# Candidate attention with separable scores: batches laid over sixteen partitions each, maxima by block transposes, and users by four column quarters of TensorE

**Trace summary.** The page is one execution under the profiler, slowest core; times in us unless marked ns, Lnnn a source line. Parts: engine busy times, 40 slices in busy tenths (PEclk is TensorE's granted clock), DMA queues, the critical chain, the costliest instruction groups (busy, mean ns, idle before and its releaser), DMA issues.

```text
span 55.6 us, 702 instructions; the slowest of 8 cores (51.7 to 55.9 us)
## 1 busy us (share of the span) xinstructions
PE 38.8 (70%) x160; PEld 30.4 (55%) x160; DVE 29.5 (53%) x157; ACT 27.4 (49%) x87; POOL 18.2 (33%) x30
## 2 busy tenths in 40 slices
PE   2998995091698999899379990799999998000000
PEld 2996985080396995378054850577887885000000
DVE  2200004341595175999999999999994406500000
ACT  0720204441550917179079969899998592000000
POOL 5002009372782078578035597153100000000000
PEclk9999999995555555799999999965555999995555
DMA  0258999999999999997899998999999999999950
GB/s 0 58 174 183 247 268 295 350 267 227 265 247 184 202 297 267 347 276 180 287 325 358 320 241 200 337 359 233 200 239 205 214 328 222 211 201 207 246 186 17
DMA packets 13445, 13.17 MB, mean 237 GB/s; under 512 B 626, under 2 KB 13442, under 8 KB 13442
## 3 DMA queue, kind: packets, MB, share of 16 engines
q1 hardware_dynamic: 13216, 13.11, 92.3%
q10 hardware_dynamic: 226, 0.03, 0.4%
HBM read 8.94 MB, written 4.19 MB: 236 GB/s over the span
## 4 chain that ended last, share of the span: by engine, by line
PE 30%; DVE 22%; DMA 17%; SPq 8%; issue 4%; ACT 3%; DVEq 1%
PE user_ps L543 18%; DMA clicked<-in_clicked_dram 17%; DVE product L324 9%; SPq L239 6%; PE user_ps L484 6%; PE short_ps L519 3%; DVE top_placed L360 2%; DVE out L476 2%; ACT out L626 2%; PE short_ps L513 2%; DVE s_hm L345 2%; DVE c_lift L384 1%; SPq L251 1%; ACT cand L589 1%; DVE c_top L375 1%
## 5 line engine op out<-in xcount | busy, mean ns | idle before, releaser
L543 PE MATMUL user_ps<-clicked,weights 128*128 128x256 f32 x64 | 19.6, 456 | 0.0
L543 PEld LDWEIGHTS user_ps<-clicked,weights 128*128 128x128 f32 x64 | 13.7, 227 | 2.8 <-issue 0.8
L324 DVE CUSTOM_DVE_ANT_0 product<-clicked,v_ps 128x256 bf16<-128x256 f32 x22 | 8.8, 441 | 9.8 <-DMA clicked<-in_clicked_dram 9.8
L484 PE MATMUL user_ps<-ones 128*128 128x128 f32 x56 | 11.7, 380 | 1.1 <-POOL ones L272 1.1
L626 ACT ACTIVATE out<-user_ps,scale 128x256 f32<-128x256 f32 x26 | 10.7, 472 | 2.7 <-DVE scale L410 1.8
L484 PEld LDWEIGHTS user_ps<-ones 128*128 128x128 f32 x56 | 10.6, 280 | 1.6 <-POOL ones L272 1.1
L286 POOL TENSOR_TENSOR pool_product<-clicked,v_h 128x256 f32<-128x256 f32 x10 | 7.2, 725 | 8.9 <-DMA clicked<-in_clicked_dram 8.9
L334 DVE CUSTOM_DVE_ANT_0 cand<-cand,v_ps 128x256 f32<-128x256 f32 x23 | 8.9, 404 | 1.7 <-DMA cand<-in_cand_dram 1.7
L293 POOL TENSOR_TENSOR cand<-cand,v_c 128x256 f32<-128x256 f32 x9 | 6.5, 730 | 8.5 <-DMA cand<-in_cand_dram 8.5
L582 ACT ACTIVATE product<-pool_product 128x256 bf16<-128x256 f32 x10 | 4.1, 415 | 5.9 <-POOL pool_product L286 5.9
L513 PE MATMUL short_ps<-ident,s_hm 128*16 128x128 f32 x8 | 2.0, 343 | 4.5 <-DVE s_hm L345 4.5
(11 more groups left out here) (51 smaller groups left out, 34.9 us busy)
## 6 DMA issues: line engine op xcount, KB each, us to landing
clicked<-in_clicked_dram SPq DMA_DIRECT2D x8, 512.0 KB, 10.1
cand<-in_cand_dram SPq DMA_DIRECT2D x8, 512.0 KB, 10.3
out_dram<-out SPq DMA_DIRECT2D x8, 512.0 KB, 7.5
w_sb<-in_w_dram SPq DMA_DIRECT2D x2, 256.0 KB, 6.1
selection_sb<-in_selections_dram ACTq DMA_DIRECT2D x1, 16.5 KB, 6.0
vectors_sb<-in_vectors_dram ACTq DMA_DIRECT2D x1, 2.0 KB, 1.6
masks_u<-in_masks_dram ACTq DMA_DIRECT2D x1, 8.0 KB, 3.1
b_sb<-in_b_dram ACTq DMA_DIRECT2D x1, 0.0 KB
```

The source lines that it names most:

```text
L324: last = nc.vector.tensor_tensor_reduce(out=product[k][:, i, :], in0=clicked_sb[k][:, i, :], in1=v_h_ps, scale=1.0, scalar=0.0, op0=ALU.mu ...
L484: nc.tensor.matmul(user_ps[0][:, 0:P], ones[:], ones[:], start=True, stop=True)
L543: one = nc.tensor.matmul(user_of(k, i), weights[k][:, i, :], clicked_sb[k][:, i, :], start=True, stop=True)
```

**Old kernel.**

- time before, three runs: 55.32, 55.45, 56.56 us (median 55.45)
- the profiled execution: span 55.9 us on its slowest core (2); other cores 51.7 to 55.6 us
- busy, of the span: PE 36.8 us (66%), DVE 29.0 (52%), ACT 27.4 (49%), POOL 18.3 (33%)
- DMA: 13.17 MB, 8.94 MB read and 4.19 MB written, mean 236 GB/s
- chain that ended last: SPq (SyncE issuing) 27%, DMA 23%, DVE 14%, ACT 13%

**Reference program.**

```python
def _L0_rec_ref(candidate_news_vector, clicked_news_vector, mask_cand, mask_hist, W1, b1, W2, b2):
    # candidate, clicked: (512, 64, 256) float32; masks (512, 64) bool; W1 (256, 512); W2 (1, 256)
    d = candidate_news_vector.shape[-1]
    w2 = W2[0]
    v_c = W1[:, :d].T @ w2
    v_h = W1[:, d:].T @ w2
    bias = jnp.dot(w2, b1) + b2[0]
    scores = jnp.einsum('bcd,d->bc', candidate_news_vector, v_c)[:, :, None] + jnp.einsum('bhd,d->bh', clicked_news_vector, v_h)[:, None, :] + bias
    neg = jnp.finfo(scores.dtype).min
    scores = jnp.where(mask_hist[:, None, :], scores, neg)
    weights = jax.nn.softmax(scores, axis=-1)
    weights = jnp.where(mask_cand[:, :, None], weights, 0.0)
    return jnp.einsum('bch,bhd->bcd', weights, clicked_news_vector)
```

**Change tried.** A partition now holds four neighbouring rows of one batch, and a batch takes sixteen partitions; a chunk is two groups of eight batches. Every contiguous run of clicked, candidate and output data, and of W1, is 4 KB where it was 1 KB (W1: 1 KB pieces of two loads), and W1 comes in one load ahead of all others, where its candidate half came after the first clicked chunk. The selection matrices are built on the core and no longer loaded. The batch maxima are found by VectorE alone: a maximum over rows, a transpose of 32 by 32 blocks, a second maximum and a second transpose. Weights are zeroed at the start by VectorE and a product with 16 columns of slots (of 32) places them. TensorE finds the users of a chunk with eight products of 32 output rows, in four column quarters; ScalarE copies them, and two products with a fixed matrix add the quarters and spread each user over its sixteen partitions. The factor of a candidate row is worked out by GpSimd for all chunks, and for the last two chunks VectorE finishes it from ScalarE's exponential on. VectorE scales the first group of each of the last two chunks with one instruction per group, ScalarE the rest. ScalarE's two broadcast exponentials per chunk are gone. The diff, cut to its core:

```diff
 P = 128
 PAIRS = 8
-USER_BANKS = 6
-POOLED_CLICKED = ((0, 1, 4), (0, 1, 4), (0, 4), (0, 4))
+GROUPS = 2
+ROWS = PAIRS // GROUPS
+BATCHES = 8
+SPAN = P // BATCHES
+POOLED_CLICKED = ((0, 1, 4), (0, 1, 4), (0, 1, 4), (0, 1, 4))
 POOLED_CAND = ((0, 1, 4), (0, 4), (0, 4), (0, 4))
-HELPED = (2, 3)
+VECTOR_TAKES = ((2, 0), (3, 0))
+VECTOR_SCALES = (2, 3)
+BLOCK = 32
...
-    clicked_v = clicked.rearrange("(k i b) h d -> k (b h) i d", i=PAIRS, b=2)
-    cand_v = cand.rearrange("(k i b) c d -> k (b c) i d", i=PAIRS, b=2)
-    out_v = out.rearrange("(k i b) c d -> k (b c) i d", i=PAIRS, b=2)
+        return sum(len(rows) for rows in pooled[:k])
+    rows_of = "(k g b) (j r) d -> k (b j) g r d"
+    clicked_v = clicked.rearrange(rows_of, g=GROUPS, b=BATCHES, r=ROWS)
+    cand_v = cand.rearrange(rows_of, g=GROUPS, b=BATCHES, r=ROWS)
+    out_v = out.rearrange(rows_of, g=GROUPS, b=BATCHES, r=ROWS)
...
+            sp.dma_start(w1_sb[:], w1_v).then_inc(w1_in, 16)
             load_clicked(0)
-            sp.dma_start(w1_sb[:, :, 0:D], w1_v[:, :, 0:D]).then_inc(w1_c_in, 16)
             for k in range(1, CHUNKS):
                 load_clicked(k)
                 load_cand(k - 1)
             load_cand(LAST)
             for k in range(CHUNKS):
-                for n in range(PIECES if k < LAST else 1):
-                    sp.wait_ge(users_taken, taken_before(k, (n + 1) * PIECE))
-                    if k == LAST - 1:
-                        sp.wait_ge(helped_users_taken, len(HELPED))
-                    store(k, n)
-            sp.wait_ge(last_users_taken, PIECE)
-            store(LAST, 1)
-            sp.wait_ge(stored, 16 * CHUNKS * PIECES)
+                for g in range(GROUPS):
+                    half = slice(g * ROWS, (g + 1) * ROWS)
+                    rows_taken, rows = taken(k, g)
+                    sp.wait_ge(rows_taken, rows)
+                    sp.dma_start(out_v[k][:, g], out_sb[k][:, half, :]).then_inc(stored, 16)
+            sp.wait_ge(stored, 16 * CHUNKS * GROUPS)
...
+            def factors(k):
+                pool.wait_ge(c_dots, k + 1)
+                pool.wait_ge(c_summed, count(POOLED_CAND, k + 1))
+                pool.wait_ge(top_kept, k + 1)
+                top_rows = over_rows(top_wide[k][:, 0:GROUPS])
+                nc.gpsimd.tensor_tensor(by_group(c_top[k][:]), by_group(s_c[k][:]), top_rows, ALU.add).then_inc(c_topped, 1)
+                pool.wait_ge(c_topped, k + 1)
+                nc.gpsimd.tensor_tensor(c_back[k][:], c_top[k][:], s_c[k][:], ALU.subtract).then_inc(c_returned, 1)
+                pool.wait_ge(c_returned, k + 1)
+                nc.gpsimd.tensor_tensor(by_group(c_lift[k][:]), by_group(c_back[k][:]), top_rows,
+                                        ALU.subtract).then_inc(c_lifted, 1)
+                pool.wait_ge(c_lifted, k + 1)
+                nc.gpsimd.tensor_scalar(c_held[k][:], c_lift[k][:], SLACK, 0.0, ALU.min, ALU.max).then_inc(c_ready, 1)
...
+            for k in range(CHUNKS):
+                nc.vector.memset(weights[k][:], 0.0).then_inc(weights_zeroed, 1)
...
+            def top_of_rows(k):
+                dve.wait_ge(h_masked, k + 1)
+                dve.wait_ge(tops_zeroed, k + 1)
+                nc.vector.tensor_reduce(out=row_top[k][:, 0:GROUPS], in_=by_group(s_hm[k][:]), axis=AX.X,
+                                        op=ALU.max).then_inc(row_topped, 1)
+            def turn_tops(k):
+                dve.wait_ge(row_topped, k + 1)
+                nc.vector.transpose(row_top_turned[k][:], row_top[k][:]).then_inc(h_turned, 1)
             def batch_top(k):
                 dve.wait_ge(h_turned, k + 1)
-                nc.vector.tensor_tensor_reduce(
-                    out=lifted[k][:], in0=turned_ps, in1=other, scale=1.0, scalar=-2.0 * CAP,
-                    op0=ALU.add, op1=ALU.max, accum_out=top[k][:]).then_inc(top_found, 1)
-            def place_top(k):
+                nc.vector.tensor_reduce(out=top[k][:], in_=row_top_turned[k][:].rearrange("p (b j) -> p b j", b=2),
+                                        axis=AX.X, op=ALU.max).then_inc(top_found, 1)
+            def spread_top(k):
                 dve.wait_ge(top_found, k + 1)
-                nc.vector.tensor_scalar(top_placed[k][:], own_pair, top[k][:, 0:1], None, ALU.mult).then_inc(top_ready, 1)
-            def keep_top(k):
-                dve.wait_ge(top_spread, k + 1)
-                nc.vector.tensor_copy(top_wide[k][:], top_wide_ps).then_inc(top_kept, 1)
+                nc.vector.transpose(top_wide[k][:], top[k][:].unsqueeze(2).to_broadcast(
+                    [P, 2, SPAN])).then_inc(top_kept, 1)
             def below_top(k):
-                nc.vector.tensor_tensor(exponent[k][:], s_hm[k][:, 0, :], top_wide_ps, ALU.subtract).then_inc(exponents, 1)
-            def add_top(k):
-                dve.wait_ge(c_dots, k + 1)
-                dve.wait_ge(c_summed, count(POOLED_CAND, k + 1))
                 dve.wait_ge(top_kept, k + 1)
-                nc.vector.tensor_tensor(c_top[k][:], s_c[k][:], top_wide[k][:], ALU.add).then_inc(c_topped, 1)
-            def take_s_c(k):
-                dve.wait_ge(c_topped, k + 1)
-                nc.vector.tensor_tensor(c_back[k][:], c_top[k][:], s_c[k][:], ALU.subtract).then_inc(c_returned, 1)
-            def take_top(k):
-                dve.wait_ge(c_returned, k + 1)
-                nc.vector.tensor_tensor(c_lift[k][:], c_back[k][:], top_wide[k][:], ALU.subtract).then_inc(c_lifted, 1)
-            def hold_lift(k):
-                dve.wait_ge(c_lifted, k + 1)
-                nc.vector.tensor_scalar(c_held[k][:], c_lift[k][:], 0.0, SLACK, ALU.max, ALU.min).then_inc(c_ready, 1)
-            def scale_sums(k):
+                nc.vector.tensor_tensor(by_group(exponent[k][:]), by_group(s_hm[k][:]),
+                                        over_rows(top_wide[k][:, 0:GROUPS]), ALU.subtract).then_inc(exponents, 1)
...
+            def place_weights(k):
+                dve.wait_ge(terms_found, k + 1)
+                dve.wait_ge(weights_zeroed, k + 1)
+                wide = [P, GROUPS, ROWS, SMALL]
+                nc.vector.tensor_tensor(
+                    weights[k][:, :, 0:SMALL].rearrange("p (g r) s -> p g r s", g=GROUPS),
+                    by_group(terms[k][:]).unsqueeze(3).to_broadcast(wide),
+                    slot_of[:].unsqueeze(2).to_broadcast(wide), ALU.mult).then_inc(weights_ready, 1)
...
+            def take_group(k, g):
+                scale_known, chunks = scaled(k)
+                dve.wait_ge(scale_known, chunks)
+                dve.wait_ge(users_ready, GROUPS * k + g + 1)
+                rows = slice(g * ROWS, (g + 1) * ROWS)
+                wide = [P, ROWS, D]
+                nc.vector.tensor_tensor(out_sb[k][:, rows, :], wide_of(k, g).unsqueeze(1).to_broadcast(wide),
+                                        scale[k][:, rows].unsqueeze(2).to_broadcast(wide), ALU.mult).then_inc(vector_taken, 1)
...
+            cand_dots(LAST, 0, 1)
+            place_weights(LAST)
+            cand_dots(LAST, 1, 4)
+            times_sum(LAST - 1)
+            keep_factor(LAST - 1)
+            cand_dots(LAST, 4, 5)
+            invert(LAST - 1)
+            cand_dots(LAST, 5, None)
+            late_scale(LAST - 1)
+            add_sums(LAST)
+            take_group(LAST - 1, 0)
+            times_sum(LAST)
             keep_factor(LAST)
-            invert_sums(LAST)
-            row_scale(LAST)
-            dve.wait_ge(scale_ready, CHUNKS)
-            for i in range(PIECE, PAIRS):
-                if i % 2 == 0:
-                    dve.wait_ge(users_ready, BANKS * LAST + i // 2 + 1)
-                nc.vector.tensor_scalar(out_sb[LAST][:, i, :], user_of(LAST, i), scale[LAST][:, i:i + 1], None,
-                                        ALU.mult).then_inc(last_users_taken, 1)
+            invert(LAST)
+            late_scale(LAST)
+            take_group(LAST, 0)
...
-            def turn_scores(k):
-                pe.wait_ge(h_masked, k + 1)
-                if k >= 2:
-                    pe.wait_ge(sums_scaled, k - 1)
-                nc.tensor.matmul(turned_ps, s_hm[k][:].rearrange("p b i -> p (b i)"), ident[:],
-                                 start=True, stop=True).then_inc(h_turned, 1)
-            def spread_top(k):
-                pe.wait_ge(top_ready, k + 1)
-                nc.tensor.matmul(top_wide_ps, own_batch, top_placed[k][:], start=True, stop=True).then_inc(top_spread, 1)
...
-            def products(k, lo, hi):
-                if lo == 0:
-                    pe.wait_ge(weights_ready, k + 1)
-                    if k == 0:
-                        pe.wait_ge(bias_ready, 1)
-                        pe.wait_ge(masks_ready, 2)
-                        pe.wait_ge(v_c_ready, 1)
-                for i in range(lo, hi):
-                    before, pair = divmod(PAIRS * k + i - 2 * USER_BANKS, PAIRS)
-                    if i % 2 == 0 and before >= 0:
```

(189 more changed lines are left out.)

332 lines of the change are left out of this document (167 added, 165 removed).

**Outcome.** The edit saved 16.5% of the run time.

The changed kernel takes 46.63 us (median of five runs, 45.97 to 46.80), the kernel before 55.59 us (median of five, 55.32 to 56.56). The ratio is 0.8345, with a 95% interval of 0.818 to 0.851; it leaves out the executions in which part of the chip ran slower, and the two medians alone give 0.839. The gain is 9.0 us. The forecast was 46.0 us, 43.0 to 51.0.

A forecast was written before the change was run, and what follows sets the result against it. The prediction took transfers as the bound: 13.11 MB at 300 to 340 GB/s plus the start gives 42 to 47 us, and the compute chain 42 to 46. Both bounds meet, hence 46.0 us, range 43.0 to 51.0.

The forecast's parts named there:

- What bounds the kernel: Whole kernel: bound by its transfers with compute hidden beneath, so time is bytes over rate plus about 3 us before data flows.
- The rate: Main queue's 13.11 MB: 300 to 340 GB/s for long runs, needing 39 to 44 us, with the start 42 to 47.
- the packets become a quarter as many: Main queue: same bytes in 4 KB packets instead of 13,216 of about 1 KB, each 62 ns, partly not for bytes.
- Where the slow part lay: Drain of stores after the engines stop at 45.8 us: ten microseconds at 205 GB/s, DMA engines showing no idle time.
- The compute: VectorE's dots: without 6.8 us of data waits they end near 39 us; with the last store, 42 to 46.
- The start: Before the first dot: the larger W1 load coming first may cost 0.5 us.
- The other side: All transfers: engines pay by byte and contention with seven other cores, giving about 56 us; within 2% had chance 0.07.

**Why the forecast of the time was right, and which of its steps failed.**

**The main cause.** The kernel is bound by its transfers before and after, and the change made the transfers of the same 13.1 MB faster, mostly because of the order in which they visit HBM. The four runs that a partition takes in one transfer now lie side by side and no longer 128 KB apart, and neighbouring partitions lie 4 KB apart where it was 1 KB. With the old addresses put back under the otherwise unchanged new kernel it took 54.83 us instead of 46.63. Of these 8.2 us, 6.2 are the order of the addresses (54.83 against 48.66 us, both in 1 KB packets, 12,816 on the main queue) and 2.0 the length of the runs (48.66 against 46.63 us). Nearly all of the 6.2 is in the stores: over all eight cores of these two runs a KB of stores occupied an engine for 46.7 ns with neighbouring runs and for 67.4 ns at the old addresses (67.5 in the kernel before), a KB of loads for 54.9 and 55.7 ns. The two runs were on different chips, where the kernel before took 55.77 and 56.24 us, so about half a microsecond of the 6.2 may be the chip's. Everything else in the change, the compute and the earlier W1 together, is what is left between 54.83 us (54.43 to 55.24) and the kernel before on that chip (54.82 to 56.40, median 56.24). That is somewhere from nothing to 1.4 us; the runs do not tell it from nothing.

**What bounds the kernel: right.** The forecast read the bound from full DMA engines and from the drain of stores after the last compute. With all compute left out, the transfers take 53.41 us with the old addresses and 46.12 us with the new ones; the new kernel with all its compute takes 54.83 and 46.63, and the kernel before 54.82 to 56.40 on the chip of the first of these.

**The rate: right in size, wrong in its reason.** The forecast took 300 to 340 GB/s for full engines, since a packet of 1 KB took 62 ns and part of that seemed a price per packet. It equated the 62 ns with 264 GB/s; the queue's own bytes and busy time give 256. Full engines moved 338 GB/s after the change. But packets of 1 KB took 52.7 ns when they were neighbours, and the new kernel with such packets needs only 48.66 us. The step that failed is "the packets become a quarter as many", as the reason for the whole term: it is worth 2.0 us, or 2.6 us in the transfers alone (48.69 against 46.12). The trace of the kernel before spoke against it: between 8 and 12 us it moved 327 GB/s and between 48 and 52 us 205, both with full engines and both in 1 KB packets, so packet size could not be what parted them. That the time came out is in part luck: the forecast took the rate of the better stretch for all, and the new addresses gave it, for another reason. The forecast had the view with the old addresses before it, "(k i b) h d -> k (b h) i d", and did not ask what lies between two runs of one partition.

The Trainium skill, "DMA: Bandwidth & Descriptors", section "Why small descriptors are slow (HBM only)", states about 3 cycles for each packet beside one for every 32 bytes. By it, as an estimate, 1 KB takes 35 cycles for 32 of data and 4 KB takes 131 for 128, so short runs would be 7% slower. The transfers alone come near: 48.69 / 46.12 is 1.056. Its section "Latency and other measured facts" reports copies that slow down as the row pitch from one partition to the next grows in powers of two: 207 GB/s at 512 KiB, near the 214 it calls full, and 103 at 4 MiB; it calls the mechanism an inference. Here it is the runs of one partition that lie 128 KB apart, with neighbouring partitions 1 KB apart. Whether the two effects are one is not shown: no run here varied the distance or made it odd.

**Where the slow part lay: not seen.** The window between 48 and 52 us of the kernel before, 205 GB/s with full engines, was read as an example of the mean rate. It was one of the slow stretches of stores at scattered addresses. With only the stores at the old addresses the transfers alone take 51.21 us, 5.1 of the 7.3 us that the old addresses and short runs cost for all, though stores are a third of the bytes. Most of the other 2.2 us is run length too: a KB of loads took 50.9 ns of an engine in 4 KB runs, 54.9 in 1 KB runs at the new addresses and 55.7 in 1 KB runs at the old. Short runs in the stores at the new addresses cost the kernel just 0.8 us (47.46 against 46.63).

**The compute: right in size, wrong in its weight.** VectorE was to end near 39 us; it ended at 38.4. Two misses cancel in that: from first dot to last scaling the forecast left 37.5 - 6.8 = 30.7 us, and it took 27.8, but it began 2.3 us later and not 0.5. The forecast then added 2 to 4 us for the last store and called the sum 42 to 46; 39 with 0.5 and 2 to 4 gives 41.5 to 43.5. On the slowest core the span ended 6 us after VectorE's last scaling. The forecast held that this bound and the transfers would meet, and that neither would hide the other. Transfers alone need 46.12 us and the whole kernel 46.63, so about half a microsecond of compute shows at most, and the ranges of the two overlap (45.57 to 46.56 and 45.97 to 46.80).

**The start: mis-sized, with no price.** The larger W1 load was to cost 0.5 us. On the slowest core the first dot came at 10.56 us instead of 8.25: the copy of W2 waited until 7.16 us for a load of 2 KB that had landed before 2.60 us in the kernel before, and behind that copy VectorE had 3 us of setup to do before its first dot. Over all eight cores the first dot came between 8.46 and 11.20 us, where it had come between 7.91 and 9.49. In a kernel bound by its transfers the late start counted for little: with all compute it took 46.63 us, and the transfers alone 46.12.

**The other side.** The forecast's way to no gain was that the engines pay by byte and contention and not by packet, at 55.6 us. Payment by packet was indeed small, 2.0 us, but the rate was not fixed by the bytes either; the order of the addresses, which that rival did not name, moved it. Contention with the other cores was not tested.

**What stays open.** Why the old order is slow, and in the stores but hardly in the loads, was not tested. The edit that brought it back changed the distance between a partition's runs and the distance between neighbouring partitions together, and no run parted the two, tried another distance, or spread the work over the sixteen engines otherwise. W1 first and each part of the new compute were not tried alone.

**What to carry to other kernels.**

When DMA engines are full and the rate is below what the same trace reaches elsewhere, look at the addresses and their order, not at the size of the packets alone: at equal packets, a partition's runs 128 KB apart in place of side by side cost 6.2 of 54.83 us here. If two stretches of one trace with packets of one size differ in rate, packet size is not the reason. Look at the drain of stores on its own, since it showed the fault most plainly (205 GB/s in its slowest stretch against about 350). A kernel of the transfers alone costs a few lines and says at once which of two bounds is the one that counts.

**What the runs showed of the hardware.**

- A store in 1 KB packets occupied a DMA engine for 46.9 ns a packet where a partition's runs are neighbours in HBM, and for 67.9 ns where they are 128 KB apart and neighbouring partitions 1 KB apart (all eight cores of two runs with loads in 4 KB runs, the first with the compute, the second without; with the compute and all runs of 1 KB it is 46.7 and 67.4). Loads in 1 KB packets took 54.9 and 55.7 ns per KB.
- In the drain this is 349 GB/s against 309, 212 and (kernel before) 205 in stretches of 4 us, with a DMA share of 1.03 or more in all: the share does not tell at what rate the engines work.
- Short runs of neighbouring addresses were cheap: 5.6% more time for all transfers at a quarter of the length.
- With all eight cores at work each core moved 382 to 417 GB/s in the same 4 us of its span (32 to 36 us of the transfers alone in 4 KB runs). The Trainium skill, "HBM Reference", section "Specifications (TRN2)", gives about 358 GB/s for a core when both of a pair stream; here the measurement is higher for that stretch, while the mean over the whole span of the new kernel, 294 GB/s, is below it.
- A load of 2 KB issued on ScalarE's queue beside SyncE's first load landed 1.6 to 2.4 us after its issue in the kernel before, where that first load is 256 KB, and 4.1 to 6.4 us after in the new kernel, where it is 512 KB: 0.2 us behind the large load on each of the eight cores. No run varied the size alone.
